# Order of loads, content products and band evictions in a four-image vision-transformer pipeline

### Which function is being tuned?

```python
outs = [einsum('bnk,kd->bnd', patches(images, p), W) + b for p in (8, 16, 32)]
h = concat([cls_tok, *outs], axis=1)
x = layernorm(h)
content = einsum('bhtk,bhsk->bhts', q + r_w_bias, k)                    # 8 heads of 64
rel = relative_shift(einsum('bhtk,rhk->bhtr', q + r_r_bias, r_k))       # the band
attn = softmax(content + rel)
h = h + einsum('bhts,bhsv->bhtv', attn, v) @ Wo + bo
h = h + gelu(layernorm(h) @ W_in + b_in) @ W_out
```

### Which lines change?

In every iteration, TensorE's content products stand ahead of the band products of the slot, and on VectorE the sums of the probabilities and the score adds stand ahead of the band's eviction. The input loads are declared as whole rows (flat, one contiguous run per partition, the fine patches in three arrays), and are dealt differently to the queues of SyncE and ScalarE. The positional keys are made among the last token tiles, the bias for the band ahead of the first transposes, with one unused product instead of two. In iteration 0 one value projection stands a slot later, and the first output projection of quad 0 stands in its slot 7 instead of in slot 0 of iteration 1. GpSimd's preparation of the third weight group stands ahead of the first bias add. `w_o` and `w_out` are loaded as flat rows too.

```diff
+KEYS_AT = len(TOK_TILES) - 3
...
 PLAN_FIRST
-    (4, 0): [("v", 1)],
-    (5, 0): [("bias", 0)],
+    (5, 0): [("v", 1), ("bias", 0)],
...
-LAST_WO = (7, 1)
+FIRST_WO, LAST_WO = (7, 0), (7, 1)
...
 planned(q, slot, part)
+             and not (q == 1 and (kind, n) == ("wo", 0))]
+    if q == 0 and (slot, part) == FIRST_WO:
+        items.append(("wo", q, 0))
...
 SyncE's queue
-            sp.dma_start(w_tok0, ins["w0"]).then_inc(ld["w0"], 16)
-            sp.dma_start(w_tok1, ins["w1"]).then_inc(ld["w1"], 16)
-            for sub in range(SUB):
-                sp.dma_start(w_tok2[:, sub], ins["w2"][:, sub]).then_inc(ld[f"w2{sub}"], 16)
-            sp.dma_start(pix_early[:, :, G * FINE:], ins["pix_fine"][:, :, G * FINE:EARLY * FINE]).then_inc(ld["fine"], 16)
+            def load_patches(sub):
+                a = sub * PC * NB
+                sp.dma_start(pix_rows[:, a:a + PC * NB], ins["pix"][:, a:a + PC * NB]).then_inc(ld[f"pix{sub}"], 16)
+            def load_large(sub):
+                a = sub * PC * D
+                sp.dma_start(w_tok2_rows[:, a:a + PC * D], ins["w2"][:, a:a + PC * D]).then_inc(ld[f"w2{sub}"], 16)
+            sp.dma_start(w_tok0_rows, ins["w0"]).then_inc(ld["w0"], 16)
+            sp.dma_start(w_tok1_rows, ins["w1"]).then_inc(ld["w1"], 16)
+            load_patches(1)
+            load_patches(3)
+            load_large(1)
+            load_large(3)
+            sp.dma_start(pix_early_rows, ins["pix_early"]).then_inc(ld["fine"], 16)
             load_weights("qk", WQ, WV)
-            sp.dma_start(pix_late, ins["pix_fine"][:, :, EARLY * FINE:]).then_inc(ld["late"], 16)
+            sp.dma_start(pix_late_rows, ins["pix_late"]).then_inc(ld["late"], 16)
...
 GpSimd, before the passes
             split(1)
+            split(2)
+            work["norm1"](1, 1, 0)
             pool.wait_ge(ld["const"], 32)
             bias(0, 0, 0)
-            split(2)
-            work["norm1"](1, 1, 0)
...
 TensorE
             for i, (kind, t) in enumerate(TOK_TILES):
+                if i == KEYS_AT:
+                    windowed_keys()
...
             def bias_bands():
-                pe.wait_ge(p_done, 2)
                 pe.wait_ge(bias_cols_done, 1)
-                for half, product in bands((s_ps[0], ot_ps), lambda rows, hh, t0, n: bias_cols[rows, hh, 0:n]):
+                for half, product in bands((pt_ps, s_ps[1]), lambda rows, hh, t0, n: bias_cols[rows, hh, 0:n]):
...
 iteration, TensorE
+                    content(lagged(q, par, slot, 0))
                     where = rel_image(q, slot)
                     if where is not None:
                         rel(where[0], where[0] % 2, where[1])
-                    content(lagged(q, par, slot, 0))
...
-            keep_streaming(2)
-            windowed_keys()
+            pe.wait_ge(p_done, 2)
+            keep_streaming(1)
+            bias_bands()
             pe.wait_ge(ld["const"], 32)
             pe.wait_ge(tok_add, len(TOK_TILES))
             xt(0, 0, 0)
-            bias_bands()
...
 ScalarE's queue (load_patches and load_large are the same functions on its queue)
-            act.dma_start(pix_early[:, :, 0:G * FINE], ins["pix_fine"][:, :, 0:G * FINE]).then_inc(ld["fine0"], 16)
-            act.dma_start(pix[:, 0], ins["pix"][:, 0]).then_inc(ld["pix0"], 16)
-            act.dma_start(b_tok[:, :, :], ins["b_tok"]).then_inc(ld["btok"], 16)
-            for sub in range(1, SUB):
-                act.dma_start(pix[:, sub], ins["pix"][:, sub]).then_inc(ld[f"pix{sub}"], 16)
+            act.dma_start(pix_first_rows, ins["pix_first"]).then_inc(ld["fine0"], 16)
+            load_patches(0)
+            act.dma_start(b_tok_rows, ins["b_tok"]).then_inc(ld["btok"], 16)
+            load_patches(2)
+            load_large(0)
+            load_large(2)
...
 iteration, VectorE
-                    where = rel_image(q, slot)
-                    if where is not None:
-                        rel(where[0], where[0] % 2, where[1])
                     if not late_sums:
                         prob_sums(lagged(q, par, slot, LAG_SUMS))
                     scores_add(lagged(q, par, slot, 0))
+                    where = rel_image(q, slot)
+                    if where is not None:
+                        rel(where[0], where[0] % 2, where[1])
...
 VectorE, before the passes: the subtraction into bias_cols stands ahead of the add of tile LARGE + 2 (before: behind norm1(0, 0, 1))
```

More of the change, by code:

```diff
@@ L179, in planned @@
     items = [("down" if kind == "held" else kind, q + QUAD_OF[kind], n) for kind, n in plan.get((slot, part), ())
-             if q + QUAD_OF[kind] < NQ and not (q == NQ - 2 and kind == "down" and n in HELD)]
+             if q + QUAD_OF[kind] < NQ and not (q == NQ - 2 and kind == "down" and n in HELD)
+             and not (q == 1 and (kind, n) == ("wo", 0))]
+    if q == 0 and (slot, part) == FIRST_WO:
+        items.append(("wo", q, 0))
     if q == NQ - 1 and (slot, part) == LAST_WO:
@@ L289, in build @@
         v_sb = arena_v[:, :].rearrange("p (r i h v) -> p r i h v", r=2, i=G, h=H)
-        w_tok2 = arena_v[:, 0:SUB * PC * D].rearrange("p (s c d) -> p s c d", s=SUB, c=PC)
+        w_tok2_rows = arena_v[:, 0:SUB * PC * D]
+        w_tok2 = w_tok2_rows.rearrange("p (s c d) -> p s c d", s=SUB, c=PC)
         w_b_late = arena_v[:, SUB * PC * D:SUB * PC * D + WCOLS - WV]
@@ L295, in build @@
             "p (r h s w) -> p r h s w", r=RAW_RING, h=HH, s=2)
-        pix = arena_r[:, 0:SUB * PC * NB].rearrange("p (s c n) -> p s c n", s=SUB, c=PC)
-        pix_late = arena_r[0:DK, SUB * PC * NB:SUB * PC * NB + KC * (B - EARLY) * FINE].rearrange(
-            "p (k n) -> p k n", k=KC)
+        pix_rows = arena_r[:, 0:SUB * PC * NB]
+        pix = pix_rows.rearrange("p (s c n) -> p s c n", s=SUB, c=PC)
+        pix_late_rows = arena_r[0:DK, SUB * PC * NB:SUB * PC * NB + KC * (B - EARLY) * FINE]
+        pix_late = pix_late_rows.rearrange("p (k n) -> p k n", k=KC)
         k_sb = sb("k_sb", [128, 2, QM, NT])
         arena_k = k_sb[:, :, :, :].rearrange("p r m n -> p (r m n)")
-        w_tok0 = arena_k[0:DK, 0:KC * D].rearrange("p (k d) -> p k d", k=KC)
+        w_tok0_rows = arena_k[0:DK, 0:KC * D]
+        w_tok0 = w_tok0_rows.rearrange("p (k d) -> p k d", k=KC)
         idle_data = arena_k[:, (KC + PC) * D:(KC + PC) * D + 640]
-        w_tok1 = arena_k[:, KC * D:(KC + PC) * D].rearrange("p (c d) -> p c d", c=PC)
+        w_tok1_rows = arena_k[:, KC * D:(KC + PC) * D]
+        w_tok1 = w_tok1_rows.rearrange("p (c d) -> p c d", c=PC)
         arena_p = sb("arena_p", [128, max(3 * RING * HT, len(TOK_TILES) * D)])
@@ L306, in build @@
         hid = sb("hid", [128, MH, NT])
-        pix_early = hid[0:DK, :, :].rearrange("p m n -> p (m n)")[:, 0:KC * EARLY * FINE].rearrange(
-            "p (k n) -> p k n", k=KC)
+        pix_fine_rows = hid[0:DK, :, :].rearrange("p m n -> p (m n)")[:, 0:KC * EARLY * FINE]
+        pix_first_rows, pix_early_rows = pix_fine_rows[:, 0:KC * G * FINE], pix_fine_rows[:, KC * G * FINE:]
+        pix_first = pix_first_rows.rearrange("p (k n) -> p k n", k=KC)
+        pix_early = pix_early_rows.rearrange("p (k n) -> p k n", k=KC)
         v_tiles = sb("v_tiles", [128, len(TILES), H * VD])
@@ L324, in build @@
         bias_cols = sb("bias_cols", [128, QM, STRIP])
-        b_tok = rel_bias[:, :, :, :].rearrange("p s h w -> p (s h w)")[:, 0:3 * D].rearrange("p (j d) -> p j d", j=3)
+        b_tok_rows = rel_bias[:, :, :, :].rearrange("p s h w -> p (s h w)")[:, 0:3 * D]
+        b_tok = b_tok_rows.rearrange("p (j d) -> p j d", j=3)
         st_sb = sb("st_sb", [T, 2, HH, T])
@@ L554, in _ @@
             sp.dma_start(b_in[:, :], ins["b_in"]).then_inc(ld["bin"], 16)
-            sp.dma_start(w_o[:, :, :], ins["w_o"]).then_inc(ld["o"], 16)
-            sp.dma_start(w_out[:, :, :], ins["w_out"]).then_inc(ld["out"], 16)
+            sp.dma_start(w_o[:, :, :].rearrange("p c d -> p (c d)"), ins["w_o"]).then_inc(ld["o"], 16)
+            sp.dma_start(w_out[:, :, :].rearrange("p m d -> p (m d)"), ins["w_out"]).then_inc(ld["out"], 16)
             sp.wait_ge(fine_wr, FINE_WRITES * 16)
@@ L688, in keep_streaming, with windowed_keys @@
                     nc.tensor.matmul(pt_ps[:, :], idle_data[:, 0:128], idle_data[:, 128:640], start=True, stop=True)
+            def windowed_keys():
+                pe.wait_ge(ld["rk"], 32)
+                for hh in range(HH):
+                    bank = (pt_ps, s_ps[1])[hh // 2]
+                    c = hh % 2 * RWIN
+                    last = nc.tensor.matmul(bank[:, c:c + RWIN], w_rk[:, hh, :], windows, start=True, stop=True)
+                    if hh % 2:
+                        last.then_inc(p_mm, 1)
             pe.wait_ge(idle_set, 1)
@@ L706, in _ @@
                         pe.wait_ge(ld["late"], 16)
-                    source, c = (pix_early, 2 * t * FINE) if 2 * t < EARLY else (pix_late, (2 * t - EARLY) * FINE)
```

(50 more changed lines are left out.)

### What does the profiler show before the change?

How to read it: one execution, slowest core, us unless ns; L and a number is a source line. 1 busy time by engine, 2 the same in 40 slices (tenths; PEclk the granted TensorE clock), 3 DMA queues, 4 the chain that set the end, 5 groups by cost and what they waited for, 6 DMA issues and landing times.

```text
span 410.7 us, 15493 instructions
## 1 busy us (share of the span) xinstructions
PE 391.6 (95%) x6564; PEld 358.9 (87%) x6564; DVE 258.6 (63%) x678; ACT 176.8 (43%) x356; POOL 91.9 (22%) x125
## 2 busy tenths in 40 slices
PE   8799989889999999999999999999999998899897
PEld 4798989779988999999999898999999997788787
DVE  0116558886749776696749674967588675774621
ACT  0003636523482337433652357244733465337331
POOL 3005452320223122310312122302231222131200
PEclk9899999989999999999999999999999999999999
DMA  8965865552534233431443143414432234320000
GB/s 283 376 169 167 297 142 136 135 132 71 127 90 105 55 88 96 115 78 43 111 118 86 47 118 83 105 43 111 106 96 63 56 81 116 82 63 11 12 17 26
DMA packets 43989, 43.72 MB, mean 106 GB/s; under 512 B 27041, under 2 KB 35761, under 8 KB 43921
## 3 DMA queue, kind: packets, MB, share of 16 engines
q1 hardware_dynamic: 41504, 39.69, 36.9%
q10 hardware_dynamic: 2384, 3.01, 2.3%
q0 software_dynamic: 32, 0.02, 0.0%
HBM read 20.11 MB, written 14.27 MB: 84 GB/s over the span
## 4 chain that ended last, share of the span: by engine, by line
PE 80%; issue 6%; DVE 5%; POOL 3%; DMA 3%; ACT 2%; ACTq 0%; POOLq 0%; DVEq 0%
PE work_ps L760 12%; PE work_ps L873 11%; PE work_ps L914 10%; PE work_ps L899 8%; PE work_ps L774 7%; PE ot_ps L859 7%; PE work_ps L786 6%; PE s_ps L828 5%; PE pt_ps L841 5%; PE work_ps L717 4%; DMA arena_r<-in_pix 3%; PE work_ps L745 1%; POOL w_blo L616 1%; PE work_ps L884 1%; PE ot_ps L717 1%
## 5 line engine op out<-in xcount | busy, mean ns | idle before, releaser
L649 POOL TENSOR_TENSOR arena_p<-arena_p,precip 85x340 f32<-85x340 f32 x64 | 48.1, 752 | 221.3 <-DVE precip L1208 221.3
L1206 DVE TENSOR_REDUCE psums<-arena_p 85x4 f32<-85x340 f32 x64 | 31.5, 492 | 42.5 <-ACT arena_p L996 42.3
L996 ACT ACTIVATE arena_p<-shifted 85x340 f32<-85x340 f32 x64 | 30.5, 487 | 59.8 <-DVE shifted L1197 59.7
L873 PE MATMUL work_ps<-w_o,arena_o 128*114 128x192 f32 (+1 forms) x288 | 51.2, 328 | 1.3 <-ACT arena_o L1014 1.3
L914 PE MATMUL work_ps<-w_out,hid 128*114 128x192 f32 (+1 forms) x288 | 51.3, 329 | 0.1
L1174 DVE TENSOR_TENSOR arena_r<-work_ps,rel_bias 85x464 f32<-85x464 f32 x64 | 37.6, 629 | 17.4 <-PE work_ps L786 17.3
L873 PEld LDWEIGHTS work_ps<-w_o,arena_o 128*114 128x114 f32 (+1 forms) x288 | 46.2, 178 | 1.7 <-issue 1.6
L914 PEld LDWEIGHTS work_ps<-w_out,hid 128*114 128x114 f32 (+1 forms) x288 | 45.8, 178 | 1.3 <-issue 0.9
L1005 ACT COPY arena_p<-pt_ps 85x340 f32<-85x340 f32 x64 | 27.9, 436 | 42.3 <-PE pt_ps L841 42.2
L859 PE MATMUL ot_ps<-arena_p,arena_v 85*32 85x85 f32 x1536 | 35.4, 238 | 3.3 <-ACT arena_p L1005 2.4
L859 PEld LDWEIGHTS ot_ps<-arena_p,arena_v 85*32 85x32 f32 x1536 | 28.9, 109 | 10.1 <-issue 5.2
(11 more groups left out here) (121 smaller groups left out, 752.9 us busy)
## 6 DMA issues: line engine op xcount, KB each, us to landing
r_scratch<-arena_r SPq DMA_DIRECT2D x64, 116.0 KB
arena_r<-r_scratch SPq DMA_DIRECT2D x32, 212.5 KB
arena_v<-v_tiles SPq DMA_DIRECT2D x16, 240.0 KB
arena_v<-in_w SPq DMA_DIRECT2D x4, 576.0 KB, 10.6
arena_v<-v_tiles SPq DMA_DIRECT2D x16, 144.0 KB
r_scratch<-arena_r SPq DMA_DIRECT2D x32, 58.0 KB
arena_r<-in_pix ACTq DMA_DIRECT2D x4, 384.0 KB, 11.8
out_h<-y_sb SPq DMA_DIRECT2D x16, 85.5 KB
```

What stands on the lines that cost most here:

```text
L649: nc.gpsimd.tensor_tensor(probn[:, buf], prob[:, buf], precip[:, buf].unsqueeze(2).to_broadcast([T, HH, T]), ALU.mult).then_inc(probn_done, 1)
L873: last = nc.tensor.matmul(bank[0:rows, 0:D], ot_sb[:, c, t0:t0 + rows], w_o[:, c, :], start=(c == 0), stop=(c == OC - 1))
L1206: nc.vector.reduce_sum(psums[:, buf], prob[:, buf], AX.X).then_inc(sum_done, 1)
```

### How long did it take before?

| | |
|---|---|
| median of 3 runs | 414.09 us (412.26 to 415.96) |
| the profiled execution, its own time | 412.72 us |
| its span in the trace | 410.7 us |
| TensorE (PE) busy | 391.6 us, 95% of the span |
| VectorE (DVE) busy | 258.6 us, 63% |
| ScalarE (ACT) busy | 176.8 us, 43% |
| GpSimd (POOL) busy | 91.9 us, 22% |
| share of TensorE in the chain of waits | 80% |
| mean granted TensorE clock | 0.992 |

### What happened to the run time?

Run time went up by 1.7%.

| | before | changed |
|---|---|---|
| median | 413.5 us | 420.48 us (419.89 to 422.36) |
| ratio, with its 95% interval | | 1.0169 (1.011 to 1.0228) |
| the profiled execution's span | 410.7 us | 418.1 us |
| mean granted TensorE clock | 0.992 | 0.996 |

The change made the kernel about 7 us slower.

A forecast was written before the change was run, and what follows sets the result against it. The prediction took TensorE to bound the kernel nearly everywhere. Its terms summed to 4.0 + 1.5 + 0.8 = 6.3 us, so 414.1 - 6.3 = 407.8 us, between 404 and 411.5.

The forecast's parts named there:

- The step that failed: Middle iterations: content products and score adds ahead of the band worth about nothing, TensorE being busy 40.72 of 41 us.
- The way to the other side: 28 bands: score adds ahead of eviction make TensorE wait 0.5 us each, 14 us; slower by over 1%: chance 0.06.
- The patches that came late: Start: second mid tile's patches arrive in time, ending TensorE's 2.23 us wait and low clock behind it, giving 4.0 us.
- Positional keys made among the last tiles, and one unused product less: Behind the tokens: one unused product gone, keys made among last tiles, about 1.5 us gained, some perhaps lost to GpSimd.
- Iteration 0: Iteration 0: the output projection and value products moved there fill perhaps 0.8 us of TensorE's 2.8 us idle.

### Why was the prediction wrong?

The prediction was 407.8 us, faster by 6.3 us than the 414.1 us it started from; measured were 420.48 us against 413.5 us, slower by 7 us (ratio 1.0169, interval 1.011 to 1.0228).

- **The main cause of the outcome** is that the new slot order makes the band products last and their PSUM banks free last. The next transposes and projections of TensorE take the same two banks and wait for VectorE to empty them. With the old order of the slots put back on TensorE and VectorE, and all else left changed, the kernel took 408.84 us, 11.6 us less. TensorE's half of the order is enough for this: with VectorE's half put back alone the kernel still took 420.85 us. With the new order alone on the kernel before it took 422.12 us, 8.5 us more than that kernel. With the new order kept and four banks in turn instead of two, it took 412.69 us, 7.8 us less, and no wait on the band's eviction was left in iterations 1 to 6 behind the opening; what four banks bring under the old order was not tried.

- **The step that failed: "I expect the part of the change that is repeated most, content products and score adds ahead of the band, to be worth about nothing."** It was drawn from TensorE being busy 40.72 of 41 us in a middle iteration. A full engine bounds what a new order can win; it says nothing of what it can lose. The order cost about 1 us in each of six middle iterations (TensorE busy 39.60 of 41 us), 0.75 us of it in the slot where projections follow the band; 4.3 us more went in iteration 0 and at its turn to iteration 1. The place to look was a slot's own timeline: before, the eviction ran beside the content products, and the banks came free just as the projections wanted them.

- **The way to the other side had the banks right, but not the engine that holds them, nor the chance.** It had the score adds, standing ahead of the band's eviction on VectorE, hold the banks 0.5 us at each of 28 bands, 14 us, and gave slower by over 1% a chance of 0.06. The banks were held, and the orders cost 11.6 us. That its 422 us lies near the measured 420.48 is in part luck: the waits were 0.33 us in one slot of an iteration and 3.18 us once, not 0.5 us at each band. And in the middle slots the band was late because TensorE made it late: VectorE began its eviction 0.1 us after the last band product. The score adds ahead of the eviction do cost where the band is early: with TensorE's old order and VectorE's new one the kernel took 429.38 us, against 408.84 with both old. Where the content products come first, VectorE's order made no difference to the time (420.85 us with the old one, 420.48 with the new). At the opening of iteration 1 alone is VectorE the cause: its eviction stood 2.3 us behind the finished band, behind sums that waited for ScalarE.

- **The patches that came late (4.0 us):** right, in size too. Between the start of the first mid tile and that of the third, 4.15 us are gone. They had stood behind three loads in their queue, not four as the prediction says. The wait of 2.23 us and the low clock behind it (0.60 and then 0.55 of full speed) are gone, the large tile begins 4.8 us earlier (16.24 us against 21.07; 0.64 of this was won ahead of the first mid tile), and the first transposes begin 4.6 us earlier.

- **Positional keys made among the last tiles, and one unused product less (1.5 us):** about 0.3 us came. Nothing of it is seen at the first transposes, as 4.6 is less than the 4.8 us won ahead. The 14 last tiles took 10.8 us with the keys among them and 9.3 us without, before: TensorE had no hole there to put them in. The query projections begin 5.1 us earlier (37.70 against 42.80 us), 0.3 more than the large tile; by the value projections 3.8 us are left.

- **Iteration 0 (0.8 us for an output projection and value products moved into it):** only the output projection came in; the value products stood in iteration 0 before and moved by one slot. With the old slot order put back, the kernel gained a further 0.4 us between quad 1's transposes and iteration 1's value products, half of what was forecast. With the new order it turned into a loss. The projection had filled the opening of iteration 1, and with it gone TensorE waited 3.18 us there, and its next 12 products took 3.65 us instead of 2.12. Put back to its place with the new orders kept, the time fell from 420.48 to 417.76 us.

The gains ahead of the iterations were real and reached the end of the kernel where the order was old: 408.84 us is 4.4 us under the 413.21 us of the kernel before on the same chip, near the 407.8 us forecast. The largest error by far was the one term put at nothing, the order.

The Trainium skill ("Perfetto Trace Analysis", Optimization Strategy) says that the same gap coming back on the engine that should be saturated can mean too few buffers in SBUF or PSUM for the next tile. The trace agrees: the 0.33 us wait of the projections came back at 103, 148, 193, 283 and 329 us, and four banks in place of two took it away. But the kernel before had the same two banks and no such wait: two were too few only with the band made last.

### What carries over to other kernels?

On an engine that is 99% busy, ask of every new order what it can lose: write down for each PSUM bank who fills it, who empties it and who takes it next, and read from one slot's timeline how much of other work lies between the first and the last. Here the products whose eviction took 1.19 us did better first, with 0.81 us of other products behind them to cover it; with them last, giving what followed other banks took most of the loss away. A piece of work that seems free to move may be the one that hides a wait where it stands.

### What did the runs show that was not expected?

Putting one of two matching orders back can be worse than either pair. In the changed kernel, with nothing else touched:

| | VectorE's old order | VectorE's new order |
|---|---|---|
| TensorE's old order | 408.84 us | 429.38 us |
| TensorE's new order | 420.85 us | 420.48 us |

VectorE's new order costs 20.5 us where TensorE makes the band early, and nothing where it makes it late.

The start can stumble where one small operation stands. The changed kernel has VectorE make the bias columns in the middle of the token tiles, for which it needs two loads of 2 KB each that stand in SyncE's queue behind the large loads of the start. In the kernel's own profile VectorE waited 2.26 us for them and TensorE didn't notice. In the profiled execution with TensorE's old order, it came free 2.4 us later (30.24 against 27.80 us); first VectorE, then GpSimd, then TensorE:

```profile
27.99 2.25 DVE L1307 TENSOR_TENSOR bias_cols<-rr_bias,rw_bias 128x128 f32<-128x128 f32 x1 [3.25 <-DMA rw_bias<-in_rw_bias]
30.17 0.61 DVE L1155 TENSOR_TENSOR arena_p<-work_ps,rel_bias 128x192 f32<-128x192 f32 x2
```

```profile
27.75 2.35 POOL L636 TENSOR_TENSOR w_lo<-arena_o,w_hi 128x1024 fp32r<-128x1024 f32 x1 [23.02 <-ACT w_hi L1087]
```

```profile
30.57 1.61 PE L751 MATMUL work_ps<-k_sb,arena_r 96*128 96x192 f32 x8 [2.32 <-DVE arena_p L1155]
31.98 1.48 PE L751 MATMUL s_ps<-k_sb,arena_r 96*128 96x192 f32 x4
33.26 1.48 PE L751 MATMUL ot_ps<-k_sb,arena_r 96*128 96x192 f32 x4
...
37.22 4.21 PE L751 MATMUL work_ps<-k_sb,arena_r 96*128 96x192 f32 x12
```

Only 0.5 us of the 2.4 are the loads: the subtraction (L1307) began at 27.99 us against 27.51. The other 2.0 us are the operation itself, which took 2.25 us instead of 0.29. It began behind the start of a long GpSimd operation (27.75 to 30.10 us) and ended just behind its end; in the profiles of the whole change and of the four other kernels with this start it began ahead of that operation and took 0.29 us in each. That the two hindered one another fits these times, and was not tried.

TensorE waited 2.32 us for a token bank, and then four products took 1.48 us where 0.81 was usual; the first transposes stood 7.0 us later than in the whole change. That part of the code is the same in both kernels, so it looks like a chance of the start and not like an effect of the order. The execution took 432.93 us, the others 427.05 to 429.58 us. Two of these others have as low a mean granted clock (0.984 and 0.988), so they may have had it too; the fastest has 0.996, and at 427.05 us is still 6.6 us over the 420.48 us of the whole change. How often it comes up in the changed kernel was not tried.
